# The second attention's projections as three products of rounded parts, with sums moved to GpSimd

## What was changed

The second attention's weights, its modulated input and the GELU results are each split in an upper part, rounded to `f32r`, and a lower part, the float32 value less the upper one. Each product of `project` becomes three products of these parts. The upper parts are written by ScalarE (a second activation beside the float32 one); the lower part of the input is made by GpSimd, those of the six GELU pieces by VectorE, placed between other operations of its step. The weights are split by ScalarE and VectorE in the last visit of the first layer's experts. The first layer of `project` uses four banks instead of two. The features' share in the output and the layer norm's bias are added to X by GpSimd instead of VectorE. In the first attention the rows of the second layer's modulation are computed at earlier places, and `next_round` of the search stands ahead of a group's statistics. Four loads of the second experts' weights (`e_w2`) start at step G - 1 instead of ahead of the attention, since the split tiles take that memory.

```diff
+            def lower_x(g):
+                for k in range(K):
+                    pool.wait_ge(aT_made, 2 * (K * g + k + 1))
+                    nc.gpsimd.tensor_tensor(aT_lo[:, k], aT[:, k], aT_hi[:, k].bitcast(f32), ALU.subtract).then_inc(aT_lo_made, 1)
+
             reciprocal_root(pool, NL0 + 1)
+            lower_x(0)
             scatter(RUNS - 1)
...
+            pool.wait_ge(l_row_step, 7)
+            lower_x(1)
+
+            def x_of(g):
+                return X[:, bass.ds(g * GT, GT)]
+
+            def all_tiles(g, a):
+                return l1_row(g // GB, a).to_broadcast([P, GT, C])
+
             def pool_step(g, u=None):
                 last = isinstance(g, int) and g == G
-                for n in norms(g)[:3] if last else norms(g):
+                alone = isinstance(g, int) and g == G - 1
+                n_x, n_next, n_f, n_out = norms(g)
+                for n in (n_x, n_next, n_f):
                     if n is not None:
                         reciprocal_root(pool, n + 1)
+                if n_x is not None and not alone and not last:
+                    pool.wait_ge(xn_made, GT * (n_x + 1))
+                    nc.gpsimd.tensor_tensor(feat_gb[:], feat[:], all_tiles(g - 1, 4), ALU.mult).then_inc(fg_step, 1)
+                    pool.wait_ge(fg_step, 2 * (g - 1) + 1)
+                    nc.gpsimd.tensor_tensor(x_of(g - 1), x_of(g - 1), feat_gb[:], ALU.add).then_inc(fg_step, 1)
+                if n_next is not None:
+                    lower_x(g + 2)
+                    pool.wait_ge(xn_made, GT * (n_next + 1))
+                    nc.gpsimd.tensor_tensor(x_of(g + 2), x_of(g + 2), all_tiles(g + 2, 1), ALU.add).then_inc(lnb_added, 1)
+                if not last:
+                    reciprocal_root(pool, n_out + 1)
...
-                        nc.scalar.activation(midT[:, a, m], bank[2 + n % 2][:], ACT.Gelu, bias=a_bias[:, a, m:m + 1]).then_inc(mid_made, 1)
+                        for to in (mid_hi[:, a, m], mid[:, n]):
+                            nc.scalar.activation(to, bank[MID_BANK[n]][:], ACT.Gelu, bias=a_bias[:, a, m:m + 1]).then_inc(mid_made, 1)
...
-                    nc.scalar.activation(aT[:, k], bank[k][:], ACT.Identity, scale=mod_col[:, 1, 1, k, bass.ds(b, 1)],
-                                         bias=mod_col[:, 1, 0, k, bass.ds(b, 1)]).then_inc(aT_made, 1)
+                    for to in (aT_hi, aT):
+                        nc.scalar.activation(to[:, k], bank[k][:], ACT.Identity, scale=mod_col[:, 1, 1, k, bass.ds(b, 1)],
+                                             bias=mod_col[:, 1, 0, k, bass.ds(b, 1)]).then_inc(aT_made, 1)
...
                             take_digit(0, h, bank[5][:, C + P:C + P + 3])
+                            next_round(0, h)
 
                         if i < GB - 1 and c == 0:
                             if b == 0 and i < 2:
@@ -1209,8 +1257,6 @@
                             ln_stats(tiles_of(g + 1), n + i + 1)
                         if b == 0 and i == GB - 1 and c == 1:
                             copy_columns(0, 2, 4, 1, bank[0])
-                        if b:
-                            next_round(0, h)
                         dve.wait_ge(exp_made, K * g + c + 1)
...
+            def lower_mid(g, pieces):
+                for n in pieces:
+                    a, m = n // K, n % K
+                    dve.wait_ge(mid_made, 12 * g + 2 * n + 2)
+                    nc.vector.tensor_tensor(mid_lo[:, a, m], mid[:, n], mid_hi[:, a, m].bitcast(f32), ALU.subtract).then_inc(hid_lo_made, 1)
...
+                if isinstance(g, int) and g == 0:
+                    lower_mid(1, range(2))
                 if n_x is not None and not alone:
                     ln_stats(tiles_of(h), n_x)
+                    if ahead:
+                        lower_mid(g + 1, (2,))
                     features()
+                elif ahead:
+                    lower_mid(g + 1, (2,))
+                if ahead:
+                    lower_mid(g + 1, (3,))
                 if n_next is not None:
                     if isinstance(g, int) and g < 2:
                         dve.wait_ge(x_back[2 + g], 16)
                     ln_stats(tiles_of(g + 2), n_next)
-                if n_x is not None and not alone and not last:
-                    add_features()
                 if ahead:
+                    lower_mid(g + 1, (4, 5))
                     v_done(g + 1, 1 - u)
                 if n_next is not None:
                     ln_apply(tiles_of(g + 2), xa_tiles, n_next, before=(aT_ready, K * (g + 2)))
-                    add_ln_bias(g + 2)
...
                 ln_stats(from_bank, n_out)
+                more = not (isinstance(g, int) and g > G - 3)
+                if more:
+                    lower_mid(g + 2, (0,))
                 scaled_norm(from_bank, out_tiles, g // GB, 0, tiles_of(g), tiles_of(g), n_out, 2 * g, (fg_step, 2 * g), (lnb_added, g + 1))
+                if more:
+                    lower_mid(g + 2, (1,))
...
+                if b == 0:
+                    pe.wait_ge(mod_loaded[2], 16)
+                    pe.wait_ge(c_wide_ready, 2)
+                    pe.wait_ge(mod_step, 4)
+                    rows(1, 0, 0)
                 turn_k(g, 1)
+                if b == 0:
+                    rows(1, 0, 1)
...
-                pe.wait_ge(aT_made, K * (g + 1))
+                pe.wait_ge(aT_lo_made, K * (g + 1))
                 for a in range(3):
                     for m in range(K):
                         i = 2 * a + m
-                        if i >= 2:
-                            pe.wait_ge(mid_made, 6 * g + i - 1)
+                        if i >= 4:
+                            pe.wait_ge(mid_made, 12 * g + 2 * (i - 3))
                         for k in range(K):
-                            last = nc.tensor.matmul(bank[2 + i % 2][:], a_w1[:, a, k, m * P:(m + 1) * P], aT[:, k], start=k == 0, stop=k == K - 1)
+                            for n, (w, x) in enumerate(((a_w1_hi, aT_hi), (a_w1_hi, aT_lo), (a_w1_lo, aT_hi))):
+                                last = nc.tensor.matmul(bank[MID_BANK[i]][:], w[:, a, k, m * P:(m + 1) * P], x[:, k], start=k == 0 and n == 0, stop=k == K - 1 and n == 2)
                         last.then_inc(mid_ready, 1)
+
+                def second_layer(a, m):
+                    for k in range(K):
+                        for n, (w, x) in enumerate(((a_w2_hi, mid_hi), (a_w2_hi, mid_lo), (a_w2_lo, mid_hi))):
+                            last = nc.tensor.matmul(bank[m][:], w[:, a, k, m * P:(m + 1) * P], x[:, a, k], start=k == 0 and n == 0, stop=k == K - 1 and n == 2)
+                    return last
+
+                pe.wait_ge(mid_made, 12 * g + 8)
+                pe.wait_ge(hid_lo_made, MID_LO + 6 * g + 2)
                 for m in range(K):
-                    for k in range(K):
-                        last = nc.tensor.matmul(bank[m][:], a_w2[:, 0, k, m * P:(m + 1) * P], midT[:, 0, k], start=k == 0, stop=k == K - 1)
-                    last.then_inc(q2_ready, 1)
-                pe.wait_ge(mid_made, 6 * (g + 1))
+                    second_layer(0, m).then_inc(q2_ready, 1)
+                pe.wait_ge(hid_lo_made, MID_LO + 6 * (g + 1))
                 for j in range(GT):
                     for k in range(K):
-                        last = nc.tensor.matmul(bank[2 + j // 2][:, (j % 2) * C:(j % 2 + 1) * C], midT[:, 2, k, j * P:(j + 1) * P], a_w2[:, 2, k],
-                                                start=k == 0, stop=k == K - 1)
+                        for n, (x, w) in enumerate(((mid_hi, a_w2_hi), (mid_lo, a_w2_hi), (mid_hi, a_w2_lo))):
+                            last = nc.tensor.matmul(bank[2 + j // 2][:, (j % 2) * C:(j % 2 + 1) * C], x[:, 2, k, j * P:(j + 1) * P], w[:, 2, k],
+                                                    start=k == 0 and n == 0, stop=k == K - 1 and n == 2)
                     if j % 2:
                         last.then_inc(v2_ready, 1)
                 for m in range(K):
                     pe.wait_ge(q2_made, K * g + m + 1)
-                    for k in range(K):
-                        last = nc.tensor.matmul(bank[m][:], a_w2[:, 1, k, m * P:(m + 1) * P], midT[:, 1, k], start=k == 0, stop=k == K - 1)
-                    last.then_inc(k2_ready, 1)
+                    second_layer(1, m).then_inc(k2_ready, 1)
...
+                            if m in (0, 5) and r and not more:
+                                if m == 0:
+                                    act.wait_ge(a_in, 16 * 11)
+                                to, src = ((a_w1_hi, a_w1), (a_w2_hi, a_w2))[m // 5]
+                                nc.scalar.activation(to[:], src[:], ACT.Copy).then_inc(w_hi_made, 1)
...
+                            if m in (2, 7) and r and not more:
+                                dve.wait_ge(w_hi_made, 4 * VISITS + m // 7 + 1)
+                                to, src, hi = ((a_w1_lo, a_w1, a_w1_hi), (a_w2_lo, a_w2, a_w2_hi))[m // 7]
```

(36 more changed lines are left out.)

## What the kernel has to compute

```python
def _mlp(x, W1, b1, W2, b2):
    h = gelu(x @ W1 + b1)
    return h @ W2 + b2
h = layernorm(x) * (1 + ca) + sa
q, k, v = _mlp(h, ..q), _mlp(h, ..k), _mlp(h, ..v)
scores = einsum('bid,bjd->bij', q, k) / sqrt(256 * 512) * tril(ones)
out = einsum('bij,bjd->bid', scores, v)
out = layernorm(out) * ln_w + ln_b
x = x + ga * out
feats = layernorm(x) * (1 + cb) + sb        # goes on to the experts
x = x + gb * (y of the experts and feats)
```

## The kernel as it stood

| | before |
|---|---|
| median of 3 runs | 1389.05 us |
| profiled execution, own time / span | 1392.13 / 1390.4 us |
| TensorE busy | 1274.8 us, 92% |
| VectorE busy | 827.1 us, 59% |
| ScalarE busy | 618.1 us, 44% |
| GpSimd busy | 401.1 us, 29% |
| mean granted clock of TensorE | 0.945 |
| first records of the first projections | 745.8 to 1000.3 us |
| busy in 950 to 975 us (of 25) | TensorE 24.57, VectorE 22.39, ScalarE 7.88, GpSimd 4.24 |

### Profiler output for the unedited kernel

The page is one execution under the profiler, slowest core; times in us unless marked ns, Lnnn a source line. Parts: engine busy times, 40 slices in busy tenths (PEclk is TensorE's granted clock), DMA queues, the critical chain, the costliest instruction groups (busy, mean ns, idle before and its releaser), DMA issues.

```text
span 1390.4 us, 24056 instructions
## 1 busy us (share of the span) xinstructions
PE 1274.8 (92%) x7916; PEld 1070.2 (77%) x7917; DVE 827.1 (59%) x2516; ACT 618.1 (44%) x1394; POOL 401.1 (29%) x321
## 2 busy tenths in 40 slices
PE   7989888878999999999998999999973699999996
PEld 4567545768999999999995566666662599999995
DVE  4357478676787767666554277768668433333332
ACT  3532254236777877777862333222210323332231
POOL 1000000012665655655643011111001233333332
PEclk9989999778999999999999999999996799999998
DMA  7001300024544544544654100000005666565650
GB/s 254 0 1 61 124 1 1 31 95 123 132 111 125 131 108 130 134 122 110 166 121 123 75 16 31 31 31 30 31 16 184 229 186 188 168 175 181 186 156 7
DMA packets 84213, 143.45 MB, mean 103 GB/s; under 512 B 13648, under 2 KB 69568, under 8 KB 77984
## 3 DMA queue, kind: packets, MB, share of 16 engines
q1 hardware_dynamic: 63328, 115.95, 24.4%
q0 software_dynamic: 20800, 26.44, 10.8%
HBM read 112.79 MB, written 30.49 MB: 103 GB/s over the span
## 4 chain that ended last, share of the span: by engine, by line
PE 70%; issue 23%; DVE 3%; ACT 2%; POOL 1%; DMA 1%; POOLq 0%; DVEq 0%; SPq 0%; ACTq 0%
PE bank L1969 13%; PE bank L1916 13%; PE bank L2164 10%; PE bank L2187 10%; PE bank L2025 6%; PE bank L2119 2%; PE bank L2034 2%; PE bank L2041 2%; PE bank L2029 2%; PE bank L2123 2%; PE bank L1899 1%; PE bank L1907 1%; PE bank L2085 1%; PE bank L2125 1%; PE bank L2095 1%
## 5 line engine op out<-in xcount | busy, mean ns | idle before, releaser
L598 POOL TENSOR_TENSOR rstd<-var_eps,half 128x4 f32<-128x4 f32 x48 | 57.2, 1192 | 559.8 <-DVE var_eps L1032 559.8
L660 POOL DMA_INDIRECT acc_dram<-y_out,put_tok x80 | 140.7, 1758 | 167.1 <-DVE y_out L1346 155.5
L1389 DVE TENSOR_TENSOR hid_lo<-hid,hid_hi 128x258 fp32r<-128x258 f32 (+1 forms) x256 | 109.1, 426 | 130.9 <-ACT hid L858 128.9
L940 ACT ACTIVATE o_midT<-bank,o_b 128x128 f32<-128x128 f32 x312 | 85.2, 381 | 202.8 <-DVE o_b L1641 189.4
L854 ACT ACTIVATE hid_hi<-bank,b_now 128x258 fp32r<-128x258 f32 (+1 forms) x256 | 123.4, 482 | 91.6 <-PE bank L1969 88.4
L1969 PE MATMUL bank<-pT_hi,w_hi 128*128 128x256 f32 (+1 forms) x512 | 150.8, 295 | 4.7 <-DVE pT_lo L1318 2.6
L1916 PE MATMUL bank<-hid_hi,w_hi 128*128 128x256 f32 (+1 forms) x512 | 147.5, 288 | 0.0
L2164 PE MATMUL bank<-oT,w_now 128*128 128x128 f32 x1248 | 147.4, 277 | 0.0
L1969 PE MATMUL bank<-pT_hi,w_lo 128*128 128x256 f32 (+1 forms) x512 | 146.0, 285 | 0.0
L1969 PE MATMUL bank<-pT_lo,w_hi 128*128 128x256 f32 (+1 forms) x512 | 145.5, 284 | 0.0
L1916 PE MATMUL bank<-hid_lo,w_hi 128*128 128x256 f32 (+1 forms) x512 | 144.8, 283 | 0.0
(11 more groups left out here) (297 smaller groups left out, 2537.2 us busy)
## 6 DMA issues: line engine op xcount, KB each, us to landing
w_now<-ew_in SPq DMA_DIRECT2D x39, 1024.0 KB, 6.3
w_raw<-L_ffn_w_in SPq DMA_DIRECT2D x32, 1024.0 KB, 5.3
e_w<-ew_in SPq DMA_DIRECT2D x8, 1024.0 KB, 10.0
feat_dram<-feat_n SPq DMA_DIRECT2D x8, 514.0 KB, 3.4
norm_dram<-xn SPq DMA_DIRECT2D x8, 512.0 KB, 3.0
acc_dram<-X SPq DMA_DIRECT2D x8, 512.0 KB, 4.0
y_dram<-X SPq DMA_DIRECT2D x8, 512.0 KB, 2.9
X<-L_attn_x_in SPq DMA_DIRECT2D x1, 2048.0 KB, 17.3
```

Source lines behind the costliest of these rows:

```text
L660: nc.gpsimd.indirect_dma_start(out=acc_dram, out_offset=rows_at(put_tok, q, j), in_=y_out[0:n, q % 2, j], in_offset=None, bounds_check=B * ...
L940: nc.scalar.activation(o_midT[:, u, m], bank[1 + m // 2][:, (m % 2) * P:(m % 2 + 1) * P], ACT.Relu, bias=o_b1[:, u, m:m + 1]).then_inc(o_m ...
L1389: nc.vector.tensor_tensor(hid_lo[:, m, 0:n], hid[:, m % 4, 0:n], hid_hi[:, m, 0:n].bitcast(f32), ALU.subtract).then_inc(hid_lo_made, 1)
```

## A guess before measuring

TensorE was taken to bound the second attention. From 1389 us, +22 for waits in six steps with features, -6 for the first two groups and -1 for the first attention gave about 1404 us, range 1388 to 1416.

## Timing with the edit

New time over old: 1.0357, so slower.

The changed kernel takes 1438.99 us in the median (1435.79 to 1440.41, 4 runs) against 1389.22 us of the kernel before (1387.17 to 1393.97, 4 runs): a ratio of 1.0357, 95% interval 1.0335 to 1.038. It is slower. The profiled executions have spans of 1434.0 and 1390.4 us, 43.6 us apart; what follows divides those 43.6 us. (The profiled execution of the changed kernel is the shortest of its four, so about 6 us of the medians' 49.8 stay out of the division.)

What follows compares the result with a forecast made beforehand.

Steps and rivals of the forecast that it cites:

- the first mechanism: Second attention: TensorE waits for VectorE's six lower parts before v and k; 3.7 us more a step, +22 us in six.
- the clock behind the wait: Second attention: a lower TensorE clock after the idle stretch would come on top; no size given.
- GpSimd's new sums fit beside this: Second attention: the sums moved to GpSimd fit beside the other engines' work; no term in the sum.
- The first two groups: Second attention: their projections have no features ahead of them and give back about 3 us each, -6 us.
- the doubled evictions: Second attention: ScalarE's doubled evictions fit beside the other work; no term in the sum.
- The first attention: First attention: reordered rows and search save 1 us.
- The way to the other side: Second attention: lower parts overlap VectorE's existing waits, eight groups save 2 us or more each, 1373 us; faster by over 0.5%: 0.15.

## Review

### Why the prediction was wrong

It forecast slower, at 1404 us (1388 to 1416), by 15 us; measured are 1439 us, 50 more than before (43.6 in the profiled executions). The direction and the first mechanism were right; none of the terms of its sum had the right size, and one that it put at nothing cost 15 us.

**The main cause, forecast, at too small a size.** The prediction said that TensorE would wait for the six lower parts that VectorE makes one behind the other, that the last comes 18.9 us after a step's start, and that a step with features loses 3.7 us in this way, 22 us in six. The last lower part came at 18.0 to 18.4 us in four of the five steps of groups 2 to 6. But the loss from a step's start to its first transpose of k (q, v and k are projected in between) was 5.0 to 6.3 us in those four steps, 9.1 in the fifth, 3.9 in group 7, in all 35.9 us. This is the main cause of the outcome: the changed kernel's TensorE stands for 43.6 us ahead of the v products (that the difference of the spans is 43.6 us too is chance), and with the lower parts made but neither read nor awaited the kernel took 28.3 us less (1410.68 us). With the sums back on VectorE as well and no lower part of the input it stood at 1397 us, still above the kernel before; when VectorE did not make the lower parts of the results at all, at 1368.05 us, with the v bias begun 14.3 us after a step's start instead of 18.3. Six subtractions a step, 0.69 us each, in the one list of operations that leads from an attention's output to the next v bias, cost 29 us even where no one read them. The 1397 us are a single execution.

**What the size missed: the clock behind the wait.** The prediction reckoned v and k at the speed of a busy TensorE, 5.6 us, and named the clock only as something that would come on top, with no number in the sum. Behind 7.1 us of idleness the granted clock was 0.50, and v alone took 5.3 us instead of 2.8. With useless products in the idle stretch the clock of the v products was 1.00 in most steps and the kernel took 1427.06 us, 11.9 less; its loss up to the k transposes was 24.7 us, near the 22 of the forecast. That it is so near is in part luck: 3 to 4 us of it come from one step, where VectorE's list itself stood still for 2.3 and 1.4 us.

**The step that failed: "GpSimd's new sums fit beside this".** The prediction took it that GpSimd has time for them, and it has. It did not ask what VectorE's operations do meanwhile. A 32-element comparison with two inputs in SBUF took 1.77 us instead of 0.19, until GpSimd's sum had ended, and these comparisons stand ahead of the state that TensorE waits for. The prediction put this at nothing and gave no reason; the attention parts, from the first transpose of k to the next step, grew by 15.0 us in groups 2 to 6. With only the sums given back to VectorE the changed kernel took 14.1 us less; with only the sums moved to GpSimd the kernel before took 13.8 us more (1401.53 us, ratio 1.0083, 1.0051 to 1.0115). Both intervals are some 4 us wide to either side, so the two agree within them. That GpSimd's sums cost this is shown; in the second of these kernels TensorE's waits for the state are 5.6 of the 10.9 us by which the attention parts of its profiled execution grew, and the clock was low in two steps more than before; how that comes from the sums stays open.

**The first two groups.** They were to give back 3 us each. Their projections do, 2 us each: from their start to the k transposes, 20.9 and 20.7 us became 19.0 and 18.5. But both projections first wait for GpSimd's lower part of the input, 3.56 and 3.92 us (0.11 and 1.24 us before). With that lower part left out they still waited 1.34 and 2.58 us, for ScalarE's second activation: so the doubled evictions did not quite fit either, at 1.2 and 1.3 us. Together with the stretch ahead of them these groups cost 1.5 us instead of saving 6.

**The first attention.** The reordered rows and search were put at 1 us less; the first expert product starts 8.7 us earlier (310.0 against 318.7 us). By the start of a norm's statistics, 4.0 us of these are there at 141 us and 9.1 at 272 us; between, the clock in 240 to 262 us was 1.00 instead of 0.77. Which of the edits there brought how much was not run, and some of it is chance: in the five variants that keep these edits, the first expert product starts at 311.1 to 312.9 us, 5.8 to 7.7 earlier than before. The gain stays: in the run of 1368.05 us the second attention's projections too start at 738.9 us, against 745.8 before.

Put together, first attention, first groups, steps up to the k transposes, attention parts: -8.7 + 1.5 + 35.9 + 15.0 = 43.7 us, where the forecast had -1 - 6 + 22 + 0 = 15.

**The way to the other side** that was named, that VectorE's lower parts overlap waits it had anyway, did not occur: in the step from 887.96 us, VectorE was busy for 6.72 of the 7.1 us that TensorE stood.

### What to carry to other kernels

A cheaper product on the busiest engine pays only where the engine that prepares its operands has slack at that place. VectorE was 59% busy before, yet reached the v bias just as TensorE had v ready (it waited 0.15 to 0.18 us for the second half of v in three of the steps), so its share said nothing; look for the chain in which the two alternate, and count what the change adds to it. And before moving elementwise work from VectorE to GpSimd, look at which VectorE operations will run beside it: here those with two SBUF inputs stood until GpSimd's operation had ended, and small ones on the path cost more than the large ones that were moved saved. Reckon a wait of several us put into TensorE's stream with the products behind it slower too: behind 4.7 to 11.1 us of waiting they ran at half clock here in all six steps.

### What the runs showed of the hardware that was not expected

- Not only two-input operations were held up by GpSimd. `feat_n`, a TENSOR_SCALAR with one SBUF tensor and a result in SBUF, took 2.86 us for its four in the changed kernel, and 4.47 in the one without the wait, instead of 1.37, where GpSimd's `lower_x` and bias sum ran. The page "SBUF — State Buffer" of the Trainium skill, section "Who interferes with whom", names `tensor_scalar` among the operations that can take the shared pair; this trace agrees.
- The lower clock also came without a long idle stretch. With the lower parts made but not read and the sums on VectorE, TensorE ran at 0.51 from 898 to 905 us behind idle stretches of 2.12 and 0.85 us, and the same four records took 2.07 instead of 1.03 us. The kernel before has no idle stretch over 0.43 us in these steps, and yet in two of the five its four records of this kind take 1.91 instead of 1.03 us; there the period is 38.3 instead of 36.6 us at a granted clock of 0.96. What sets it off in these stretches of small products was not worked out.
- VectorE's own list stands still once in the second attention's loop, with nothing that it waits for (timeline of VectorE of the changed kernel; "issue" is idle time that the profile gives no cause):

```profile
941.52 0.69 DVE L1488 TENSOR_TENSOR mid_lo<-mid,mid_hi 128x512 fp32r<-128x512 f32 x1
944.55 0.06 DVE L1066 MEMSET mean<- 128x4 f32 x1 [2.34 <-issue]
944.69 0.75 DVE L1068 BATCH_NORM_STATS2 stat<-X 128x6 f32 x2
946.79 0.75 DVE L1068 BATCH_NORM_STATS2 stat<-X 128x6 f32 x2 [1.35 <-issue]
```

  In the kernel before there is one of 3.18 us too (at 924.8 us), at which TensorE did not wait; now, 2.34 and 1.35 us, it makes that step 3 to 4 us longer than the others (49.47 us), and the same step is the longest in every variant of it. With only the sums moved in the kernel before, VectorE stood still for no more than 0.34 us in this loop. What it is was not settled; it stands at the beginning of the loop's second turn, but no run tested whether it comes from there.
